# Output bias as TensorE products, keys split by ScalarE and GpSimd, and unread products in TensorE's waits, in a macaron attention block

### Which function is being tuned?

```python
B, T, D = 2, 1024, 128        # H = 16 heads of 8, G = 4 key groups, M = 64, INNER = 16
def ffn(x, Win, bin_, W1, b1, W2, b2, Wout, bout):
    s = einsum('btd,dm->btm', x, Win) + bin_
    h = relu(s[..., None] * W1 + b1)
    g = einsum('btmh,mh->btm', h, W2) + b2
    return einsum('btm,md->btd', g, Wout) + bout
def attn(x, Wq, Wk, Wv, Wo, E):                     # k, v repeated for the 4 heads of a group
    scores = (q * hd**-0.5) @ k.T
    dist = clip(pos[None, :] - pos[:, None], -127, 127) + 127
    scores += einsum('bhqd,kqd->bhqk', q, E[dist])  # q scaled
    return (softmax(scores) @ v) @ Wo.T
x = x + 0.5 * ffn(layernorm(x))
x = x + attn(layernorm(x))
x = x + 0.5 * ffn(layernorm(x))                     # the same weights
```

### What does the change do?

The output bias is no longer added to the input by POOL (`x_biased`); PE adds it as eight products of a row of ones and the bias, ahead of each `widen`, which then accumulates. The residual reads the input itself. ACT makes three fewer relus of batch 1 ahead of batch 0's projections, and PE sums two fewer ahead of its transposes. The four steps of the keys' split for batch 0 go from DVE to ACT (casts) and POOL (subtractions). On DVE the queries' split now comes ahead of the last steps of `e_rows`. The first unit's queries are loaded from ACT's queue. PE makes unread bfloat16 products (`spin`) ahead of the first `qe`, behind each of the first 16, and ahead of the transposes of round 3. The last feed-forward uses other banks.

```diff
-ACT_FIRST = 11
+ACT_FIRST = 8
-        bout = sb("bout", [P, D], F32)
+        bout = sb("bout", [1, D], F32)
+        one_row = sb("one_row", [1, P], F32)
-        k32 = [v[0:2 * G * HD, :] for v in (flat_of(x_biased[0]), part(2, T))]
-        k_rest = [v[0:2 * G * HD, :] for v in xn_t]
+        k32 = [v[0:2 * G * HD, :] for v in (flat_of(spare[0]), part(2, T))]
+        k_rest = [v[0:2 * G * HD, :] for v in (flat_of(spare[1]), xn_t[1])]
-        FFN_S, FFN_HIDDEN = (2, 6, 6, 2), (3, 7, 5, 3)
-        FFN_OUT = ((0, 1), (4, 1), (4, 6), (0, 1))
+        FFN_S, FFN_HIDDEN = (2, 6, 6, 2), (3, 7, 5, 5)
+        FFN_OUT = ((0, 1), (4, 1), (4, 6), (7, 3))
 # SyncE: load_q(eng, u) takes its queue as an argument
-            load_q(0)
-            load_q(1)
+            load_q(sp, 1)
 # GpSimd
-            pool.wait_ge(bout_loaded, 16)
-            pool.tensor_scalar(bout[:], bout[:], 0.5, None, ALU.mult).then_inc(bout_halved, 1)
-            pool.wait_ge(bout_halved, 1)
-            for b in range(B):
-                pool.wait_ge(x_loaded[b], 16)
-                x_biased_of(b, x_in[b])
+            pool.memset(one_row[:], 1.0).then_inc(one_row_ready, 1)
...
+            pool.wait_ge(k_split_step, 1)
+            pool.tensor_tensor(k_rest[0], k32[0], k_split[0][:, 0, :], ALU.subtract).then_inc(k_split_step, 1)
+            pool.wait_ge(k_split_step, 3)
+            pool.tensor_tensor(k_split[0][:, 2, :], k_rest[0], k_split[0][:, 1, :], ALU.subtract).then_inc(k_split_step, 1)
...
-            x_biased_of(0, x1[:, 0:QT, :])
             rstd_of(5)
-
-            pool.wait_ge(xn_ready, 6 * QT)
-            x_biased_of(1, x1[:, QT:2 * QT, :])
 # ScalarE
-            relus(1, ACT_ORDER[1][ACT_FIRST:])
+            act.wait_ge(k_shifted, 2)
+            act.copy(k_split[0][:, 0, :], k32[0]).then_inc(k_split_step, 1)
+            relus(1, ACT_ORDER[1][ACT_FIRST:ACT_FIRST + 4])
+            act.wait_ge(k_split_step, 2)
+            act.copy(k_split[0][:, 1, :], k_rest[0]).then_inc(k_split_step, 1)
+            relus(1, ACT_ORDER[1][ACT_FIRST + 4:])
+            load_q(act, 0)
 # VectorE
-                                             in1=flat(x_biased[b][:, 4 * c:4 * c + 4, :]),
+                                             in1=flat(src[:, 4 * c:4 * c + 4, :]),
...
+            dve.wait_ge(q_scaled, 2)
+            split_q()
             dve.wait_ge(e_step, 6)
             # ... e_rows as before
-            dve.wait_ge(q_scaled, 2)
-            split(q_split, q32, q_rest, q_split_step)
-            dve.wait_ge(k_shifted, 2)
-            dve.wait_ge(v_in_psum, 1)
-            split(k_split, k32, k_rest, k_split_step)
 # TensorE
+            def out_bias(r):
+                pe.wait_ge(bout_loaded, 16)
+                pe.wait_ge(one_row_ready, 1)
+                for t in range(QT):
+                    pe.matmul(ps[:, FFN_OUT[r][t // 4], P * (t % 4):P * (t % 4) + P], one_row[:], bout[:],
+                              start=(t % 4 == 0), stop=False, skip_group_check=True)
...
-                                     g_t[b][rows, P * (t % 4):P * (t % 4) + P], wout[rows, :], start=True, stop=True)
+                                     g_t[b][rows, P * (t % 4):P * (t % 4) + P], wout[rows, :], start=False, stop=True,
+                                     skip_group_check=True)
...
+            out_bias(0)
             widen(0)
...
+            def spin(count, bank):
+                for i in range(count):
+                    pe.matmul(ps[:, bank, P * (i % 4):P * (i % 4) + P], ident16[:], ident16[:], start=True, stop=True)
+
+            pe.wait_ge(ident16_ready, 1)
             pe.wait_ge(q_scaled, 2)
             pe.wait_ge(k_shifted, 2)
             pe.wait_ge(e_ready, 3)
+            spin(48, 5)
...
             for j in range(8):
                 qe(j)
+                spin(4, 5)
+            out_bias(1)
             widen(1)
             for i in range(3):
                 far(i)
+
+            pe.wait_ge(v_ready, QT)
+            spin(24, 2)
             transposes(3)
             for j in range(8, 12):
                 qe(j)
+                spin(4, 4)
...
             for j in range(12, Q_FIRST):
                 qe(j)
+                spin(4, 4)
...
                 project_out(c, 2 + c, proj_in_psum)
+            out_bias(2)
+
+            pe.wait_ge(x2_ready, 2)
+            out_bias(3)
             transposes(5)
```

More of the change, by code:

```diff
@@ L335, in macaron_attention @@
         x_in = [tiles(0), tiles(2)]
-        xn, xn_t, x_biased = [tiles(1), None], [part(1, T), None], [tiles(1), tiles(2)]
+        xn, xn_t, spare = [tiles(1), None], [part(1, T), None], [tiles(1), tiles(2)]
         xn[1], xn_t[1] = tiles(2), part(2, T)
@@ L375, in macaron_attention @@
         diag_ready = sem("diag_ready")
-        bout_halved = sem("bout_halved")
+        one_row_ready = sem("one_row_ready")
         e_step = sem("e_step")
@@ L388, in macaron_attention @@
         xnt_by_dve = sem("xnt_by_dve")
-        x_biased_ready = sem("x_biased_ready")
         s_in_psum = sem("s_in_psum")
@@ L462, in flat, with load_q @@
             return v.rearrange("p t d -> p (t d)")
+        def load_q(eng, u):
+            if u >= QSETS:
+                eng.wait_ge(t_filled, T_DONE[u - QSETS])
+            if u == 0:
+                eng.wait_ge(q_stored, PARTS_STORED)
+            if u == QT:
+                eng.wait_ge(q_stored, 2 * PARTS_STORED)
+            s = u % QSETS
+            for base in (0, HB):
+                eng.dma_start(q_set[base:base + KS, s, :, :], q_rows[u // QT, :, 2 * (u % QT):2 * (u % QT) + 2, :]
+                              ).then_inc(q_loaded[s], 16)
         block = ctx.enter_context(nc.Block())
@@ L498, in store_k @@
                 sp.dma_start(dst, src).then_inc(k_stored, 16)
[L500 to L508, removed]
             def load_k(group, half):
@@ L566, in _ @@
                 store_qe(1, quarter)
-            load_q(2)
-            load_q(3)
+            load_q(sp, 2)
+            load_q(sp, 3)
             sp.wait_ge(g_ready, 2)
@@ L585, in _ @@
             load_k(1, 1)
-            load_q(4)
+            load_q(sp, 4)
             sp.wait_ge(x_new, 4)
@@ L600, in _ @@
                 if 1 <= v and v + 4 < UNITS:
-                    load_q(v + 4)
+                    load_q(sp, v + 4)
                 if 1 <= v and v + 2 < UNITS:
@@ L644, in rstd_of @@
                                        ).then_inc(rstd_ready, 1)
-            def x_biased_of(b, src):
-                bout_all = bout[:].rearrange("p (o d) -> p o d", o=1).broadcast_to([P, QT, D])
-                pool.tensor_tensor(x_biased[b], src, bout_all, ALU.add).then_inc(x_biased_ready, 1)
             rstd_of(0)
@@ L848, in _ @@
             act.dma_start(w_chan[:], w_channels).then_inc(channels_loaded, 16)
-            act.dma_start(bout[:], b_out.partition_broadcast(P)).then_inc(bout_loaded, 16)
+            act.dma_start(bout[:], b_out.rearrange("(p d) -> p d", p=1)).then_inc(bout_loaded, 16)
             act.dma_start(e_rev[:, 0:NE], E_t).then_inc(e_loaded, 16)
@@ L1015, in g_total, with residual @@
                                          op0=ALU.add, op1=ALU.add).then_inc(g_ready, 1)
-            def residual(r, dst):
-                b = r % B
-                dve.wait_ge(x_biased_ready, r + 1)
+            def residual(r, src, dst):
                 for c in range(2):
@@ L1023, in residual, with split_q @@
                     dve.scalar_tensor_tensor(out=flat(dst[:, 4 * c:4 * c + 4, :]), in0=ps[:, FFN_OUT[r][c], :], scalar=0.5,
-                                             in1=flat(x_biased[b][:, 4 * c:4 * c + 4, :]),
+                                             in1=flat(src[:, 4 * c:4 * c + 4, :]),
                                              op0=ALU.mult, op1=ALU.add).then_inc(x_new, 1)
[L1027 to L1035, removed]
+            def split_q():
+                dve.tensor_copy(q_split[0][:, 0, :], q32[0]).then_inc(q_split_step, 1)
+                dve.wait_ge(q_split_step, 1)
+                dve.tensor_tensor(q_rest[0], q32[0], q_split[0][:, 0, :], ALU.subtract).then_inc(q_split_step, 1)
+                dve.wait_ge(q_split_step, 2)
+                dve.tensor_copy(q_split[0][:, 1, :], q_rest[0]).then_inc(q_split_step, 1)
+                dve.wait_ge(q_split_step, 3)
+                dve.tensor_tensor(q_split[0][:, 2, :], q_rest[0], q_split[0][:, 1, :], ALU.subtract).then_inc(q_split_step, 1)
             def place_v(b):
@@ L1051, in _ @@
             g_total(0)
-            residual(0, x1_of[0])
+            residual(0, x_in[0], x1_of[0])
             layer_norm(2, x1_of[0])
@@ L1161, in slot @@
                     hidden_sum(2, range(IN_SLOTS))
-            residual(1, x1_of[1])
+            residual(1, x_in[1], x1_of[1])
             moments(3, x1_of[1])
@@ L1186, in _ @@
             hidden_sum(3)
-            residual(2, xn[0])
+            residual(2, x1_of[0], xn[0])
             g_total(3)
-            residual(3, xn[1])
```

(1 more changed line is left out.)

### Where does the old version spend its time?

How to read it: one execution, slowest core, us unless ns; L and a number is a source line. 1 busy time by engine, 2 the same in 40 slices (tenths; PEclk the granted TensorE clock), 3 DMA queues, 4 the chain that set the end, 5 groups by cost and what they waited for, 6 DMA issues and landing times.

```text
span 494.7 us, 12407 instructions
## 1 busy us (share of the span) xinstructions
PE 448.5 (91%) x4464; PEld 223.0 (45%) x4464; DVE 434.7 (88%) x1123; ACT 388.9 (79%) x731; POOL 210.5 (43%) x435
## 2 busy tenths in 40 slices
PE   1989369889999999999999999999999999999485
PEld 1344032345454454554555545545555544443252
DVE  4877865997999999999999999999999899757965
ACT  1865224568999999999999999999999778799152
POOL 6930038794635435373443635544354522210020
PEclk9979655658999999999999999999999999999958
DMA  4002899979988896988989798798979720000002
GB/s 135 1 0 81 218 295 359 359 236 362 317 267 256 252 349 222 301 284 249 280 258 341 223 301 278 236 285 262 335 231 285 228 76 5 4 2 0 0 1 85
DMA packets 82069, 102.14 MB, mean 206 GB/s; under 512 B 4884, under 2 KB 77916, under 8 KB 82008
## 3 DMA queue, kind: packets, MB, share of 16 engines
q1 hardware_dynamic: 81216, 100.86, 65.5%
q10 hardware_dynamic: 792, 0.50, 0.4%
HBM read 61.52 MB, written 39.44 MB: 204 GB/s over the span
## 4 chain that ended last, share of the span: by engine, by line
PE 78%; DVE 11%; DMA 3%; issue 3%; POOL 3%; ACT 2%; SPq 0%; DVEq 0%; ACTq 0%; POOLq 0%
PE ps L1354 24%; PE ps L1340 14%; PE ps L1331 10%; PE ps L1314 10%; PE ps L1290 6%; PE ps L1222 4%; PE ps L1231 2%; DVE far_max L1096 2%; PE ps L1371 2%; PE ps L1198 2%; DVE bias L1006 1%; DVE norms L948 1%; PE ps L1240 1%; DMA bias<-in_x 1%; DMA q<-max_row 1%
## 5 line engine op out<-in xcount | busy, mean ns | idle before, releaser
L881 ACT ACTIVATE probs<-ps 128x512 f32<-128x512 f32 x512 | 266.9, 617 | 13.3 <-PE ps L1340 11.9
L1314 PE MATMUL ps<-k,q 48*128 48x512 bf16 (+3 forms) x704 | 181.1, 336 | 1.8 <-DVE near_max L1093 1.1
L1093 DVE CUSTOM_DVE_ANT_0 score_copy<-ps,bias 128x512 bf16<-128x512 f32 x256 | 166.4, 688 | 10.3 <-PE ps L1314 7.4
L1096 DVE TENSOR_REDUCE far_max<-ps 128x1 f32<-128x512 f32 x256 | 165.6, 683 | 5.8 <-PE ps L1314 5.8
L1354 PE MATMUL ps<-probs,v_all 128*32 128x512 f32 x1024 | 137.2, 608 | 1.5 <-ACT probs L881 1.5
L1340 PE MATMUL ps<-q,k 51*128 51x512 bf16 (+3 forms) x704 | 132.1, 322 | 0.3 <-ACT qe_stage L874 0.2
L1331 PE MATMUL ps<-ident,bias 64*128 64x64 f32 x1408 | 112.1, 228 | 0.2
L1331 PEld LDWEIGHTS ps<-ident,bias 64*128 64x128 f32 x1408 | 105.6, 140 | 14.6 <-ACT probs L881 7.2
L874 ACT COPY qe_stage<-ps 128x512 f32<-128x512 f32 x128 | 74.5, 592 | 29.6 <-PE ps L1290 23.8
L1314 PEld LDWEIGHTS ps<-k,q 48*128 48x128 bf16 x704 | 55.7, 95 | 34.5 <-DVE far_max L1096 15.0
L688 POOL TENSOR_SCALAR_AFFINE_SELECT bias<-bias 128x384 f32<-128x384 f32 (+1 forms) x64 | 37.1, 580 | 64.9 <-DMA bias<-qe_dram 64.8
(11 more groups left out here) (102 smaller groups left out, 377.8 us busy)
## 6 DMA issues: line engine op xcount, KB each, us to landing
bias<-qe_dram SPq DMA_DIRECT2D x64, 768.0 KB, 7.8
qe_dram<-qe_stage SPq DMA_DIRECT2D x64, 512.0 KB, 8.9
q<-q_rows SPq DMA_DIRECT2D x32, 192.0 KB, 8.2
k<-k_rows SPq DMA_DIRECT2D x28, 102.0 KB
bias<-in_x SPq DMA_DIRECT2D x2, 512.0 KB, 5.7
out<-bias SPq DMA_DIRECT2D x4, 256.0 KB, 2.5
q_rows<-bias SPq DMA_DIRECT2D x1, 768.0 KB, 3.6
q_rows<-late_rows SPq DMA_DIRECT2D x1, 768.0 KB, 11.3
```

Of the source, the lines that this page charges most:

```text
L881: act.activation(probs[:, 4 * (n % 2) + t, :], ps[:, from_bank, :], ACT.Exp).then_inc(t_freed, 1)
L1093: dve.tensor_tensor_reduce(score_copy[:, t, :], ps[:, from_bank, :], bias[:, s, h, qt, :], 1.0, -3.0e38, ALU.add, ALU.max, near_max[:, par ...
L1096: dve.tensor_reduce(far_max[:, par, tile:tile + 1], ps[:, from_bank, :], AX_X, ALU.max).then_inc(s_freed, 1)
L1314: yield pe.matmul(out, q_set[rows, s, h, P * qt:P * qt + P], keys, start=True, stop=True)
```

### How fast was the old version?

| | before |
|---|---|
| time, median of 3 runs | 494.27 us (493.76 to 495.2) |
| the profiled execution | 496.51 us, span 494.7 us |
| PE busy | 448.5 us (91%) |
| DVE busy | 434.7 us (88%) |
| ACT busy | 388.9 us (79%) |
| POOL busy | 210.5 us (43%) |
| mean granted clock of PE | 0.923 |
| granted clock 62 to 75, 75 to 87, 87 to 100, 100 to 112 us | 0.50, 0.61, 0.66, 0.50 |
| granted clock 125 to 460 us; 472 to 480 us | 1.00; 0.50 |
| DMA share 62 to 75, 75 to 87, 87 to 100 us | 0.91, 1.05, 1.06 |

### What was expected?

The prediction took a chain of short steps at clock 0.5 to 0.66, then PE full at full clock, as the bound, so start savings carry forward; gains 1.0 + 1.2 + 3.2 + 1.4 = 6.8 us gave 487.5 us, range 483 to 492.8.

### Faster or slower?

Slower: a run takes 1.2% more time than it did.

The changed kernel took 502.07 us (median of 4 runs, 497.19 to 502.9) against 494.74 us: ratio 1.0117, interval 1.0075 to 1.0158; the quotient of the two medians alone is 1.0148. The forecast was 487.5 us. The profiled execution took 501.56 us, span 499.5; that of the kernel before took 496.51 us, 1.8 above its median, so the two traces lie 4.8 us apart and the medians 7.3.

A forecast was written before the change was run, and what follows sets the result against it.

The forecast's parts named there:

- Spinning keeps the clock up: Batch 1's transposes and query projections: unread products keep full clock, halving their time, up to 5 us; 3.2 us taken.
- The queries' load leaves earlier: Start: the first queries' load, issued from ACT's queue, leaves at about 52.4 and not 53.57, gaining 1.2 us.
- the likeliest sum: Whole kernel: the four expected gains, 1.0 + 1.2 + 3.2 + 1.4 = 6.8 us, giving 487.5 us.
- Two hidden products fewer ahead of the transposes: Ahead of batch 0's transposes: two products fewer save 1.7 us, less 0.7 for the output bias, leaving 1.0 us.
- The bias products in the tail raise the clock: Tail: bias products fill waits ahead of last transposes and bottleneck, full clock halves them, 2.1 us, 1.4 taken.
- The way to a slower kernel: Clock stays half: 48 spins cost 2 us, later groups 3, bias before second widening 3; 500 us; slower: chance 0.05.

### Why was the prediction wrong?

The change made the kernel 7.3 us slower by the medians (ratio 1.0117). The main cause, 4.3 to 4.5 us of it: the eight groups of four unread bfloat16 products behind query-embedding products 8 to 15. They ran at half clock, 0.54 us each, on a stretch in which TensorE was the chain already, ahead of batch 1's projections. With these groups alone taken out of the changed kernel the time went from 502.07 to 497.82 us (intervals of the ratio 1.0075 to 1.0158 and 1.0027 to 1.0091, which overlap a little); with them alone put into the kernel before it went from 494.98 to 499.51 (ratio 1.0093, interval 1.0063 to 1.0123). Of the kernels with the keys' split and the output bias of the change, the three with these groups took 500.87 to 502.07 us and the three without them 496.26 to 498.44. In both pairs of traces the distance from batch 1's last transpose to its first query projection is 5.79 us without the groups and 10.45 to 10.46 with them.

Point by point:

- **"Spinning keeps the clock up", 3.2 us to be won in batch 1's transposes and projections.** This is the step that failed, and it failed twice. The clock did not stay: with the 48 products and the first groups it was at full until 63.6 us (without them it fell between 56 and 58), but it fell there with TensorE busy, and from 76 to 90 us it was 0.50 in stretches of 2 us that TensorE filled to 2.00. One projection took 2.00 us, before as after. In between it was full from 70.4 to 73.8 us, behind the 24 unread products, and this gained nothing: the transposes waited for VectorE's normalisation. With the 24 products kept and the early ones left out it stayed at half there. And the sum had a gain for these products but no cost: four products behind each of the second eight are 8 x 0.54 = 4.3 us (the distance grew by 4.67). The Trainium skill ("TensorE: Matmul & The Clock Gate", section "What's actually happening") says that the half clock is the default and that activity releases it; by that rule these groups should have raised the clock, and the trace does not agree: TensorE was busy 2.00 of every 2.00 us from 76 to 90 us, at 0.50. Nor did one product of 512 columns in place of four of 128 help (500.87 us, still 0.50 at 88 to 90 us). Behind 75 us the clock came back only when the projections were running, in the kernel before, in the kernel after and in every experiment.
- **The early 48 products and eight groups.** They cost the first query-embedding product about 1.9 us (56.51 us with them, 54.63 without) and gave most of it back in the output bias, which takes 1.98 us at full clock and 3.71 at half. In the traces the kernel with them was still 2.7 us behind at batch 1's first projection: 1.1 from the moments, and 1.6 from the normalisation, which fell beside GpSimd's work on the bias and took 3.75 us in place of 2.13. But without them the kernel took 501.52 us, against 502.07: no difference clear of the spread. What used up the 2.7 us stays open.
- **"The queries' load leaves earlier", 1.2 us.** The direction was right and the size too small: the load left at 50.30 us and no longer at 53.57 (1.3 of it because the queries' split began earlier), and without unread products the first query-embedding product stood at 54.51 and no longer at 58.06, about 1.2 of it because the queries' split began earlier in that execution. But the gain did not reach the residual of batch 1, since the output bias of batch 1 had been left out of the likeliest sum: its eight products stand between the query-embedding products and the second widening, where TensorE has no wait, and cost 3.71 us at half clock there.
- **Keys' parts off VectorE.** The prediction had no term for it. VectorE got rid of 3.8 us of work and took on 1.3 us ahead of its hidden units, but two of its steps stretched while GpSimd subtracted: one to 2.15 us from 0.29, the other to 2.24 from 0.43. Batch 1's total of hidden units came at 59.74 us, before at 59.89. The widening waited for this total only when the bias was moved out of its way, and then for 0.29 us, so in these traces the two stretched steps delayed nothing else. The Trainium skill ("SBUF — State Buffer", section "Who interferes with whom") says that VectorE in a two-port mode and GpSimd block each other for whole instructions; the trace agrees, since the two slow steps end within 0.3 us of GpSimd's subtractions (2.86 and 2.41 us).
- **"Two hidden products fewer ahead of the transposes", 1.0 us net of 0.7 for the output bias.** The eight bias products ahead of the first widening took 1.98 us on the chain, and not 0.7. What is left of the gain is not resolved. The traces of one and the same start differ by more: the kernel before and the kernel before with only late groups added have the same program up to there, and batch 0's projections began at 42.63 us in the one and at 39.87 in the other.
- **"The bias products in the tail raise the clock", 1.4 us.** They did not: the last transposes took 2.28 us and the bottleneck 1.99, as before. From the last unit's outputs to the end it was 32.8 us after and 34.0 before. But it was 34.6 without unread products, with the tail of the changed kernel, and 35.7 with only the late groups added, with the tail of the kernel before: a gain there is not shown.
- **The way to a slower kernel** that the prediction named had the mechanism: unread products at half clock and the bias ahead of the second widening, 500 us. It was given a chance of one in twenty. What spoke for it was in the trace of the kernel before: from 75 to 87 us TensorE had been busy 11.69 of 12 us, at a granted clock of 0.61.

```profile
75.00:87.00 12.00, 11.69 (x38) 3.31 (x35) 7.76 (x13) 5.47 (x10) 9.97 (x20) 0.61 1.05 350
```

The rest of the change, without unread products, took 496.26 us against 494.98, ratio 1.0031 (1.0002 to 1.006): at best it is worth nothing. Moving the bias of batch 1 into TensorE's wait won 1.54 us at batch 1's moments (64.91 and no longer 66.45) and none at the first product of the exponents, 106.8 us, which waited for a transfer of 5.3 us; that kernel took 498.44 us. Why it ended above 496.26 stays open.

### What carries over to other kernels?

Work that only keeps an engine busy has a price on every row in which that engine is the chain; price it at the clock that the stretch has now, not at the one it is meant to bring. Before trusting filler to raise TensorE's clock, look in the profile for a stretch in which the engine is already full at half clock: here there was one, and filler of the same kind made it longer. Before steps go from VectorE to GpSimd, look at what VectorE does at that time: here two of its steps stretched beside GpSimd's by 3.7 us together, as much as it had given away.

### What did the runs show of the hardware?

The granted clock fell to half with TensorE busy without a gap (2.00 us in each stretch of 2 us from 60 to 66, clock 1.00, 0.89, 0.50). It was up once more from 70 to 74 us (0.90, 0.95), and from 76 us on it stayed at half under bfloat16 products of 48 or 128 rows that filled TensorE, until the float32 projections of 512 columns ran: 0.78 in 90 to 92 us in the kernel after, 1.00 in 86 to 88 with the late groups alone. What it is in those products that counts was not found; their width was not it. Four products of 128 columns and one of 512 took the same 0.54 us at half clock. A step of VectorE that takes 0.29 us took 2.15 us beside a subtraction of GpSimd of 2.86 us.
